# A recommender tower on one core: the matching pieces of two embedding tables are loaded by one transfer

### Which function is being tuned?

```
e = stack([tbl_f[ids[:, f]] for f in range(26)], axis=1)      # 512 x 26 x 128
combined = concatenate([dense[:, None, :], e], axis=1)        # 27 features of 128
inter = einsum('bfd,bgd->bfg', combined, combined)[:, iu, ju] # upper triangle
h = concatenate([dense, inter, dense], axis=1)
h = maximum(h @ W_top1 + b_top1, 0)                           # 607 -> 512
h = maximum(h @ W_top2 + b_top2, 0)                           # 512 -> 256
y = h @ W_top3
```

### Which lines change?

The host puts the pieces in DRAM in the order in which they are loaded, so that the matching pieces of a pair lie side by side, and one transfer brings both into two neighbouring slots of the ring. A slot pair is reloaded when both low parts of its last use are made. For pairs to begin at an even slot, the first table's last piece of four parts is cut into two of two parts, so there are 26 pieces instead of 25 and one more low part for VectorE. ScalarE's split of a piece waits for the transfer that holds it.

```diff
--- before.py
+++ after.py
@@ -33,7 +33,7 @@
 def group_cuts(g):
 
     if g == 0:
-        return ((0, 2), (2, 4), (6, 4))
+        return ((0, 2), (2, 4), (6, 2), (8, 2))
     return tuple((c, min(PIECE_PARTS, GROUP_PARTS[g] - c)) for c in range(0, GROUP_PARTS[g], PIECE_PARTS))
 
 
@@ -54,7 +54,7 @@
 TURN_BEHIND = {(1, 4): 0, (1, 9): 1, (2, 3): 2, (2, 7): 3, (3, 3): 4, (3, 7): 5, (4, 3): 6, (4, 7): 7, (5, 3): 8, (5, 7): 9}
 
 
-LOW_BEHIND = ((0, 1), (0, 3), (0, 5), (0, 7), (0, 9), (1, 0), (1, 2), (1, 4), (1, 5), (1, 7), (1, 9), (2, 0), (2, 2), (2, 5), (2, 7), (3, 0), (3, 2), (3, 5), (3, 7), (4, 0), (4, 2), (4, 5), (4, 7), (5, 0), (5, 2))
+LOW_BEHIND = ((0, 1), (0, 3), (0, 5), (0, 6), (0, 8), (0, 9), (1, 0), (1, 2), (1, 4), (1, 5), (1, 7), (1, 9), (2, 0), (2, 2), (2, 5), (2, 7), (3, 0), (3, 2), (3, 5), (3, 7), (4, 0), (4, 2), (4, 5), (4, 7), (5, 0), (5, 2))
 
 WARM = (4, 3)
 
@@ -279,11 +279,14 @@
 
         y_rows_at = layer1_ps[0:tiles, P:2 * P]
 
-        def piece_in_memory(q):
+        def transfer_of(q):
+
             g, t, first, count = PIECES_HOT[q]
-            at = (sum(HOT_PARTS[:hot_table(g, t)]) + first) * dim
-            return hot_tables[:, at:at + count * dim]
-
+            return q - t
+
+        def pieces_in_memory(q, together):
+            at = sum(count for g, t, first, count in PIECES_HOT[:q]) * dim
+            return hot_tables[:, at:at + together * PIECES_HOT[q][3] * dim].rearrange("p (t x) -> p t x", t=together)
 
         with nc.Block() as block:
 
@@ -297,19 +300,21 @@
                         sp.wait_ge(one_hot_made, parts_through(g - ids_ring, GROUP_PARTS[g - ids_ring] - 1))
                     sp.dma_start(hot_ids_sb[:, g % ids_ring, 0:size, :], hot_ids[:, first:first + size, :]).then_inc(hot_ids_in[g], 16)
 
-                def load_piece(q):
+                def load_pieces(q):
+                    together = len(HOT_GROUPS[PIECES_HOT[q][0]])
                     if q >= piece_ring:
 
-                        sp.wait_ge(lo_made, q - piece_ring + 1)
-                    sp.dma_start(piece_columns(table_sb, q), piece_in_memory(q)).then_inc(piece_in[q], 16)
+                        sp.wait_ge(lo_made, q + together - piece_ring)
+                    slot = q % piece_ring
+                    sp.dma_start(table_sb[:, slot:slot + together, 0:PIECES_HOT[q][3] * dim], pieces_in_memory(q, together)).then_inc(piece_in[q], 16)
 
                 sp.dma_start(ids_sb[:, 0:2, :], ids[:, 0:2, :]).then_inc(first_ids_in, 16)
                 for q in pieces_of(0):
-                    load_piece(q)
+                    load_pieces(q)
                 for g in range(1, n_groups):
                     load_hot_ids(g)
-                    for q in pieces_of(g):
-                        load_piece(q)
+                    for q in pieces_of(g)[::2]:
+                        load_pieces(q)
                     if g == 1:
                         sp.dma_start(ids_sb[:, 2:, :], ids[:, 2:, :]).then_inc(ids_in, 16)
                     if g == 3:
@@ -391,7 +396,7 @@
 
                 def split(these):
                     for q in these:
-                        act.wait_ge(piece_in[q], 16)
+                        act.wait_ge(piece_in[transfer_of(q)], 16)
                         if q >= piece_ring:
 
                             act.wait_ge(part_used, piece_uses(q - piece_ring))
@@ -786,10 +791,11 @@
     low_halves = _np.ascontiguousarray(ids.T[list(HOT)]).view(_np.int16)[:, ::2]
 
     hot_tables = []
-    for i, parts in zip(HOT, HOT_PARTS):
+    for g, t, first, count in PIECES_HOT:
+        i, parts = HOT_GROUPS[g][t], GROUP_PARTS[g]
         padded = _np.zeros((128 * parts, dim), w1.dtype)
         padded[:tables[i].shape[0]] = tables[i]
-        hot_tables.append(padded.reshape(128, parts * dim))
+        hot_tables.append(padded.reshape(128, parts * dim)[:, first * dim:(first + count) * dim])
 
     args = [
         give("ids", _np.concatenate([table_starts[:, None], _np.concatenate([single, by_unit], axis=2)], axis=1)),
```

### Where does the old version spend its time?

The page is one execution under the profiler, slowest core; times in us unless marked ns, Lnnn a source line. Parts: engine busy times, 40 slices in busy tenths (PEclk is TensorE's granted clock), DMA queues, the critical chain, the costliest instruction groups (busy, mean ns, idle before and its releaser), DMA issues.

```text
span 102.3 us, 2523 instructions
## 1 busy us (share of the span) xinstructions
PE 95.4 (93%) x927; PEld 79.2 (77%) x927; DVE 76.5 (75%) x181; ACT 62.2 (61%) x168; POOL 62.6 (61%) x70
## 2 busy tenths in 40 slices
PE   4939999999999999999999999999999999989981
PEld 2317777888788888788887998999999898978850
DVE  4649999999999999999973399992830877966010
ACT  5379867928947957867213499936706938382400
POOL 7877877777777777777777777777777600000000
PEclk9995799999999999999999999999999999999999
DMA  2899998899999994222432122213212210000000
GB/s 62 262 348 376 362 336 252 215 290 360 380 376 341 299 322 139 63 67 64 117 85 77 51 58 51 58 51 82 54 51 64 75 29 0 6 0 0 0 0 1
DMA packets 8972, 14.90 MB, mean 146 GB/s; under 512 B 2340, under 2 KB 3904, under 8 KB 8832
## 3 DMA queue, kind: packets, MB, share of 16 engines
q1 hardware_dynamic: 6896, 10.68, 31.1%
q0 software_dynamic: 1920, 3.94, 14.6%
q10 hardware_dynamic: 144, 0.13, 0.5%
HBM read 14.47 MB, written 0.00 MB: 141 GB/s over the span
## 4 chain that ended last, share of the span: by engine, by line
PE 82%; ACT 8%; DMA 4%; issue 1%; DVE 1%; SPq 1%; ACTq 0%; DVEq 0%
PE gram_ps L694 22%; PE gram_ps L696 21%; PE layer_ps L647 11%; PE gram_ps L639 11%; PE layer_ps L668 7%; PE turn_ps L606 5%; ACT pairs L443 5%; DMA table_sb<-in_hot_tables 4%; PE turn_ps L647 2%; ACT hidden_t L456 1%; ACT features_t L383 1%; PE gram_ps L647 1%; DVE table_lo L508 1%; ACT table_hi L398 1%; PE layer_ps L677 1%
## 5 line engine op out<-in xcount | busy, mean ns | idle before, releaser
L372 POOL DMA_INDIRECT rows<-in_gathered_tables,row_at x60 | 59.7, 995 | 18.2 <-issue 17.5
L694 PE MATMUL gram_ps<-one_hot,table_hi 128*128 128x512 f32 x94 | 39.0, 415 | 1.8 <-DVE table_lo L508 1.7
L696 PE MATMUL gram_ps<-one_hot,table_lo 128*128 128x512 f32 x94 | 37.8, 402 | 0.0
L519 DVE TENSOR_SCALAR one_hot<-hot_ids_sb,row_ids 128x1024 fp32r<-128x1024 int16 (+1 forms) x52 | 34.7, 704 | 0.0
L548 DVE COPY pairs<-gram_ps 27x128 f32<-27x128 f32 (+3 forms) x76 | 19.7, 259 | 10.4 <-PE gram_ps L639 9.4
L694 PEld LDWEIGHTS gram_ps<-one_hot,table_hi 128*128 128x128 f32 x94 | 18.2, 194 | 7.9 <-DVE one_hot L519 2.2
L696 PEld LDWEIGHTS gram_ps<-one_hot,table_lo 128*128 128x128 f32 x94 | 18.3, 195 | 3.5
L443 ACT COPY pairs<-gram_ps 27x128 f32<-27x128 f32 (+3 forms) x68 | 15.8, 233 | 5.5 <-PE gram_ps L639 4.8
L404 ACT ACTIVATE layer_ps<-table_hi 128x512 f32<-128x512 f32 (+1 forms) x25 | 14.2, 572 | 8.0 <-DVE table_lo L508 7.8
L508 DVE TENSOR_TENSOR table_lo<-table_sb,layer_ps 128x512 fp32r<-128x512 f32 (+1 forms) x25 | 16.1, 643 | 1.6 <-ACT layer_ps L404 1.4
L639 PEld LDWEIGHTS gram_ps<-features_t 128*59 128x59 f32 x512 | 15.2, 135 | 2.0 <-issue 1.3
(11 more groups left out here) (42 smaller groups left out, 29.8 us busy)
## 6 DMA issues: line engine op xcount, KB each, us to landing
table_sb<-in_hot_tables SPq DMA_DIRECT2D x22, 256.0 KB, 5.3
hot_ids_sb<-in_hot_ids SPq DMA_DIRECT2D x5, 256.0 KB, 5.3
w_pairs_sb<-in_w_pairs SPq DMA_DIRECT2D x1, 1024.0 KB, 8.7
rows<-in_gathered_tables,row_at POOLq DMA_INDIRECT x60, 3.7
w_dense_sb<-in_w_dense SPq DMA_DIRECT2D x1, 512.0 KB, 5.8
w_sb<-in_w SPq DMA_DIRECT2D x1, 512.0 KB
table_sb<-in_hot_tables SPq DMA_DIRECT2D x3, 128.0 KB, 6.0
dense_sb<-in_dense_f SPq DMA_DIRECT2D x1, 256.0 KB, 6.0
```

Source lines behind the costliest of these rows:

```text
L372: pool.indirect_dma_start(rows[:, p % rows_ring, m, :], None, gathered_tables, bass.IndirectOffsetOnAxis(ap=row_at[:, t, at:at + 1], axis= ...
L519: nc.vector.tensor_scalar(one_hot_at(g, c)[:, 0:size, :], hot_ids_sb[:, g % ids_ring, 0:size, :], row_id(g, c), None, ALU.is_equal).then_i ...
L694: nc.tensor.matmul(hot_bank(g, t), piece_columns(table_hi, q, c), one_hot_at(g, c)[:, t, :], start=(c == 0), stop=False)
L696: last = nc.tensor.matmul(hot_bank(g, t), piece_columns(table_lo, q, c), one_hot_at(g, c)[:, t, :], start=False, stop=(c == GROUP_PARTS[g] ...
```

### What were the times without the change?

| | before |
|---|---|
| time, median of 3 | 104.0 us |
| the profiled execution's own time | 103.85 us |
| span of that profile | 102.3 us |
| TensorE matmul busy | 95.4 us (93%) |
| VectorE busy | 76.5 us (75%) |
| ScalarE busy | 62.2 us (61%) |
| GpSimd busy | 62.6 us (61%) |
| loads of hot tables | 22 of 256 KB, 3 of 128 KB |
| mean DMA rate | 146 GB/s |

### What did the forecast say?

The prediction took TensorE's start and then its feeder, VectorE, to bound the kernel. Merging added nothing and the cut up to 0.15 us less overlap, so 104.0 + 0.1 = 104.1 us, range 103.2 to 105.1 us.

### Faster or slower?

Slower: a run takes 1.2% more time than it did.

| | before | after |
|---|---|---|
| median of 26 executions each | 104.66 us (103.95 to 105.47) | 106.35 us (105.05 to 107.57) |
| ratio to before, 95% interval | | 1.0122 [1.0092, 1.0152] |
| the profiled execution's own time | 103.85 us | 105.74 us |
| its span | 102.3 us | 103.9 us |
| start of the first pair product on TensorE | 55.80 us | 57.62 us |

The kernel became 1.2% slower. The ratio leaves out executions more than 1.5% above the fastest of their kernel, which cuts the upper part of a wide spread: the two medians stand 1.6% apart.

The account below looks back on a forecast made before the run.

Parts of the forecast that it names:

- VectorE sets the pace, and that a delay ahead of 16 us moves the end one for one: One-hot stage: VectorE feeds TensorE, busy from 6.93 us, so work added there before 16 us moves the end one for one.
- nothing of the merging lies on the path, because ScalarE had waited for table pieces only twice: Table loads: ScalarE's two waits, 2.4 us in all, were for first-table pieces, still loaded one by one; merging adds nothing.
- the cut costs 0.15 us of VectorE, less what overlaps: First table's last piece: two low parts of 0.42 us replace one of 0.69 us, 0.15 us more on VectorE, less overlap.
- late landing of a merged load is the way to the other side, for 105.4 us: Second group's last pair: at the longest landing, 9.5 us, it comes at 17.1 us; VectorE stands 1.4 us, giving 105.4 us.
- the second piece of the first table may land earlier, the way down: Start of the kernel: smaller pieces follow it in the queue; landing half a microsecond earlier would give about 103.6 us.
- ten issues fewer on the sync queue buy nothing: Sync queue: the change takes away ten issues but moves the same bytes, with nothing of the merging on the path.

### Why was the prediction wrong?

The forecast was no change, 104.1 us with a range to 105.1 us; the kernel took 106.35 us against 104.66 us, 1.2% slower by the comparison. The main cause is that the first pair of pieces of the second group, the first that comes merged, lands too late. It landed at 10.32 us, where its two pieces had landed at 7.9 and 8.6 us; ScalarE stood 2.00 us for it, VectorE then 1.94 us, and the one-hot stage ended 1.82 us later. With that pair issued ahead of 256 KB of ids and everything else of the change kept, the kernel took 104.57 us, a ratio of 1.0011 [0.9985, 1.0037] to the kernel before. The delay has two sources of similar size: the merging itself, and the cut of the first table's last piece in two, which puts one more issue ahead of the pair. The same exchange with the ids was not run without the change, so it shows that the time comes back when the pair comes sooner; the shares of the two sources come from the runs with single loads below.

**That VectorE sets the pace, and that a delay ahead of 16 us moves the end one for one: right.** A low part at 16.50 us moved to 18.33 us, by 1.83 us, and the end of the stage by 1.82 us. With the cut alone it was 0.50 and 0.68 us, so one for one holds to some 0.2 us. It also held only while TensorE kept its full clock: in a profile with a stretch at 1.2 GHz (ScalarE taking the pair's pieces one by one) VectorE's last low part began within 0.1 us of the changed kernel's, and the stage ended 0.35 us later.

**That nothing of the merging lies on the path, because ScalarE had waited for table pieces only twice: wrong, and the step that failed.** An absent wait was taken for slack. In the kernel before, the second piece of the pair landed 5.1 us after its issue at 3.57 us, at 8.6 us, and ScalarE, with two activations in 1.22 us from 8.08 us on, took it up at that moment. ScalarE's copy ended at about 9.8 us and VectorE, free just then, began the low part at 9.82 us. So there was no room for a delay anywhere on this path. Merging delays it in two ways. First, ScalarE can begin the first piece only when the second is there too: from the last landing to VectorE's low part it took 1.70 us with the pair merged and 1.17 us with each piece by its own load, and the 0.53 us between them is one activation. Second, the pair landed later: 10.2 to 10.6 us in the three profiles with it merged behind the ids, 9.65 and 9.67 us in the two with all loads single. In times: with the same order in DRAM and the same cut, but single loads, 105.04 us, ratio 1.0046 [1.0019, 1.0074]; merged 106.35 us, 1.0122 [1.0092, 1.0152]. With the merged load made of rows of 2 KB instead of 4 KB it was 1.0127 [1.0076, 1.0177], so it is the joint transfer and not its row length.

The Trainium skill, "DMA: Bandwidth & Descriptors", section "Why a DMA increments its semaphore by 16 and not by 1", says that the engines of one transfer finish independently and the semaphore counts them, so a transfer is there when its slowest engine is. The trace agrees: the sixteen shares of the merged pair landed from 7.2 to 10.3 us, half of them by 8.0 us. Why the slow ones fell further behind than with single loads was not settled. With only this pair apart and the later pairs merged the pieces landed at 9.6 and 10.2 us, where with all loads single they landed at 9.0 and 9.7 us. That hints at the merged load behind them, but the ratio, 1.0074 [1.0029, 1.0119], decides nothing.

**That the cut costs 0.15 us of VectorE, less what overlaps: mis-sized, and for the wrong reason.** The cut alone took 105.08 us, ratio 1.0063 [1.0033, 1.0094], some 0.7 us. VectorE stood 0.85 us just behind the additional work, for a piece that had landed at 9.65 us, so the wait swallows that work; what costs is the queue. One more issue of 0.47 us stands ahead of the pair, and by an estimate two loads of 128 KB at 0.47 us each supply some 280 GB/s, less than the 352 that the engines had moved from 4 to 8 us; with the cut alone they moved 296. The cut kept and the second group's 256 KB of ids issued from ScalarE's queue, the rate was 350 again, the pair landed at 7.3 and 8.2 us, and the kernel took 103.73 us, a ratio of 0.9943 [0.9912, 0.9973]. How much of the cut's cost is the later issue and how much the thin supply was not taken apart.

**That late landing of a merged load is the way to the other side, for 105.4 us: right in kind, at the wrong load.** It was priced at 1.4 us for the last pair of the second group, used at 16.5 us. That pair was in time: ScalarE began on it at 15.03 us without idle time. The one that came late was the first, for which VectorE stood 1.94 us. That 1.4 us on 104.0 us is near the measured 1.2% is luck.

**That the second piece of the first table may land earlier, the way down: it did, by less.** VectorE's low part for it began at 6.75 us instead of 6.93, and the later wait took the 0.18 us back.

**That ten issues fewer on the sync queue buy nothing: right in size only.** The saved issues come after the first pair. Ahead of it there is one more, of 0.47 us.

Part of the miss in absolute time is the base: 104.0 us in the three executions known then, 104.66 us in 26. It does not explain the ratio.

### What carries over to other kernels?

A wait that the profile doesn't show is not slack: before you delay a load, or join it to another, read its landing against the moment at which its user takes it up. Merging loads lets the first piece wait for the last, so it is cheap in a stream that runs ahead (no later pair was waited for in the changed kernel) and dear for the first load that someone waits for; keep that one small and early, and issue what is needed later (here 256 KB of ids, whose place was worth 1.1% with the merged loads and 1.2% with the cut alone, as much as the whole change) behind it or from another queue. Count the issues ahead of the first load that matters, too: one more, of 0.47 us, went with a landing 1.0 us later and a rate of 296 instead of 352 GB/s. That small loads in a row starve the engines would fit, but no run here separates it from the later issue.

### What did the runs show of the hardware that was not expected?

One transfer of 512 KB moved its bytes no faster than two of 256 KB: 285 GB/s from 4 to 8 us with merged loads (231 with rows of 2 KB), 278 with the same kernel and single loads, 352 in the kernel before.

Issuing 256 KB from a second queue gained 0.6% over the kernel before, and 1.2% over the kernel that differs only in this, with the same bytes to move. The Trainium skill, "DMA: Bandwidth & Descriptors", section "Rules for kernel authors", says that spreading loads over issuing engines brings no bandwidth, as they share the same sixteen engines, and only saves issue time. The runs agree: the rate was 350 against 352 GB/s, and the gain came with the order and the time of issue.

A wait of TensorE can cost twice. With the changed kernel's pair taken by ScalarE one piece at a time, TensorE waited 1.76 and 0.79 us, and behind it five matmuls and more took 0.43 us each instead of 0.23 (mean granted clock 0.50 from 14 to 16 us, which is 1.2 GHz). VectorE's last low part of the stage began at 50.40 us, against 50.34 us in the profile of the changed kernel, which had no such granted clock, but the stage ended at 57.97 us against 57.62. With the merged load made of rows of 2 KB it was the same on a larger scale: a wait of 2.50 us, seven matmuls of 0.43 us from 15.28 us on, a last low part at 50.48 us, and the end of the stage at 58.45 us.

Of the changed kernel's 28 executions with a clock on record, two more than in the table, nine had a mean granted clock of 0.997 or more, with a median of 105.69 us, and 19 had 0.984 or less, with a median of 106.81 us. That such a stretch causes this difference fits, but was not shown. The kernel before had one too, from 8 to 11.4 us (mean granted clock 0.51), and no row shows that it lost by it: its matmuls at 16.09 and 42.18 us still waited for VectorE.
